# Key planes of the quantised cross attention laid over all 128 partitions

### What is the reference?

```python
q = (x @ Wq + bq).reshape(1, B * N, H, hd)
kv = (cond @ Wkv + bkv).reshape(1, -1, 2, H, hd)
k, v = (kv[:, :, 0], kv[:, :, 1])
q = _fq_sym(q * scale, axis=-1)      # after the transposes to (1, H, rows, hd)
k = _fq_sym(k, axis=-1)
v = _fq_sym(v, axis=2)
attn = jnp.einsum('bhqd,bhkd->bhqk', q, k)
attn = jax.nn.softmax(attn.astype(jnp.float32), axis=-1)
attn = _fq_unsigned(attn, axis=-1)
out = jnp.einsum('bhqk,bhkd->bhqd', attn, v)
```

### What was edited?

The stored planes are laid out plane by plane, so that the 64 channels of a pair of heads are neighbours. In the buffer, planes 0 and 1 of a pair together fill 128 partitions (kA, 2,048 keys), and plane 2 fills 128 partitions by holding the range's first 1,024 keys in the lower half and its last 1,024 in the upper (kB). A range so takes 6 KB of a partition for 8, and the ring has four. A load is four DMAs of 64 partitions in place of one of 96. The query matrix of a pair is now block diagonal, 128 x 128, repeated for both halves of the rows; a bank of scores is a matmul of 128 rows and one of 64 rows, both 128 columns wide, accumulated in PSUM. Seven ranges are issued before the stage, and the zeroing is gone.

```diff
-        self.qT = self.sb(ctx, "qT", [P, H, C], BF16)
+        self.qT = self.sb(ctx, "qT", [P, NP, P], BF16)
-        self.kT3_d = nc.dram_tensor("kT3_d", [D, 3, KEYS], BF16, kind="Internal").ap()
+        self.kT3_d = nc.dram_tensor("kT3_d", [3, D, KEYS], BF16, kind="Internal").ap()
...
-                loads.go_on(sp, range(loads.RING, 2 * loads.RING - 1))
+                loads.go_on(sp, range(loads.RING, loads.STORED_EARLY))
                 kv.sync_stored(sp, kv.EVENTS)
-                loads.go_on(sp, range(2 * loads.RING - 1, 2 * loads.RING))
+                loads.go_on(sp, range(loads.STORED_EARLY, loads.RING + loads.EARLY_RANGES))
...
-                        if n < len(BEFORE):
-                            loads.zero(act, j - events[0], N_ZERO)
...
-                for part in range(3):
-                    last = nc.vector.tensor_copy(q3[:, :, part:3 * HD:3], heads[0:C])
+                by_head = q[:].rearrange("p (a u d) -> p u a d", u=2, d=HD)
+                for u in range(2):
+                    lanes = slice(u * C, (u + 1) * C)
+                    for side in range(2):
+                        rows = side * 2 * HD + u * HD
+                        last = nc.vector.tensor_copy(q3[lanes, :, rows:rows + HD], by_head[lanes, u])
...
-    RING = 3
+    RING = 4
+    EARLY_RANGES = 3
+    STORED_EARLY = 5
...
-    EARLY = RING * RANGE // BANK
+    EARLY = EARLY_RANGES * RANGE // BANK
...
-        self.kT = self.ring_words.bitcast(BF16).rearrange("p (i u k) -> p i u k", i=self.RING, u=2)
+        words = self.RING * self.RANGE // 2
+        ring = env.common[:, KEYS:KEYS + words + words // 2].bitcast(BF16)
+        self.kA = ring[:, 0:2 * words].rearrange("p (i k) -> p i k", i=self.RING)
+        self.kB = ring[:, 2 * words:].rearrange("p (i k) -> p i k", i=self.RING)
...
     def load_keys(self, sp, n):
-        p, r = divmod(n, self.NR)
-        k0, k1 = self.RANGES[r]
-        src = self.env.kT3_d[p * 2 * HD:(p + 1) * 2 * HD].rearrange("(u d) a k -> (d a) u k", u=2)[:, :, k0:k1]
-        sp.dma_start(self.kT[0:3 * HD, n % self.RING, :, 0:k1 - k0], src).then_inc(self.k_loaded[n % self.RING], 16)
+        (p, r), i = divmod(n, self.NR), n % self.RING
+        (k0, k1), half, rows = self.RANGES[r], self.RANGE // 2, slice(p * 2 * HD, (p + 1) * 2 * HD)
+        for a in range(2):
+            sp.dma_start(self.kA[a * 2 * HD:(a + 1) * 2 * HD, i, 0:k1 - k0], self.env.kT3_d[a, rows, k0:k1]).then_inc(self.k_loaded[i], 16)
+        for a in range(2):
+            b0, b1 = k0 + a * half, min(k0 + (a + 1) * half, k1)
+            if b0 < b1:
+                sp.dma_start(self.kB[a * 2 * HD:(a + 1) * 2 * HD, i, 0:b1 - b0], self.env.kT3_d[2, rows, b0:b1]).then_inc(self.k_loaded[i], 16)
+            else:
+                sp.sem_inc(self.k_loaded[i], 16)
...
-        i, at = (p * self.NR + k0 // self.RANGE) % self.RING, k0 % self.RANGE
-        for u in range(2):
-            last = self.env.nc.tensor.matmul(dst[u * C:(u + 1) * C, 0:n], self.env.qT[:, 2 * p + u, :], self.kT[:, i, u, at:at + n], start=True, stop=True)
-        return last
+        i, at, half = (p * self.NR + k0 // self.RANGE) % self.RING, k0 % self.RANGE, self.RANGE // 2
+        side = slice(at // half * 2 * HD, (at // half + 1) * 2 * HD)
+        self.env.nc.tensor.matmul(dst[:, 0:n], self.env.qT[:, p, :], self.kA[:, i, at:at + n], start=True, stop=False)
+        return self.env.nc.tensor.matmul(dst[:, 0:n], self.env.qT[side, p, :], self.kB[side, i, at % half:at % half + n], start=False, stop=True)
...
-                        for n in range(2 * RING, NP * NR):
+                        for n in range(RING + loads.EARLY_RANGES, NP * NR):
```

More of the change, by code:

```diff
@@ L295, in sync @@
             for a in range(3):
-                sp.dma_start(kT3_d[:, a, :].rearrange("(g p) k -> p g k", p=P)[:, :, g * GT * P:g * GT * P + self.width(g)],
+                sp.dma_start(kT3_d[a].rearrange("(g p) k -> p g k", p=P)[:, :, g * GT * P:g * GT * P + self.width(g)],
                              self.k3[:, g % 2, a, :, 0:self.width(g)]).then_inc(self.k_stored[g % 2], 16)
@@ L1305, in quantised_queries @@
         q, s, inv = sb("q", [P, D]), sb("s", [P, H]), sb("inv", [P, H])
-        q3 = sb("q3", [C, H, P], BF16)
+        q3 = sb("q3", [P, NP, P], BF16)
         w_loaded, q_full, q3_ready, qT_full, qT_ready, step = sem("w_loaded"), sem("q_full"), sem("q3_ready"), sem("qT_full"), sem("qT_ready"), sem("step")
         misc, q_ps, qT_ps = env.bank[5:8]
-        N_ZERO = sum(BEFORE)
         def early_chunks(k):
@@ L1351, in _ @@
                 dst = qT_ps.bitcast(BF16)
-                for h in range(H):
-                    last = nc.tensor.transpose(dst[:, h * C:(h + 1) * C], q3[:, h], env.identb[0:C, 0:C])
+                for p in range(NP):
+                    last = nc.tensor.transpose(dst[:, p * P:(p + 1) * P], q3[:, p], env.identb[:])
                 last.then_inc(qT_full, 1)
@@ L1359, in _ @@
                             pe.wait_ge(qT_ready, 1)
-                            pe.wait_ge(loads.first_zeroed, N_ZERO)
                         loads.early_scores(pe, m)
@@ L1376, in _ @@
                 act.wait_ge(qT_full, 1)
-                nc.scalar.copy(qT[:].rearrange("p h n -> p (h n)"), qT_ps.bitcast(BF16)).then_inc(qT_ready, 1)
+                nc.scalar.copy(qT[:].rearrange("p a n -> p (a n)"), qT_ps.bitcast(BF16)).then_inc(qT_ready, 1)
                 others(3)
@@ L1450, in __init__ @@
         self.first_scores = env.common[:, 0:KEYS]
-        self.ring_words = env.common[:, KEYS:KEYS + self.RING * self.RANGE]
-        self.kT = self.ring_words.bitcast(BF16).rearrange("p (i u k) -> p i u k", i=self.RING, u=2)
+        words = self.RING * self.RANGE // 2
+        ring = env.common[:, KEYS:KEYS + words + words // 2].bitcast(BF16)
+        self.kA = ring[:, 0:2 * words].rearrange("p (i k) -> p i k", i=self.RING)
+        self.kB = ring[:, 2 * words:].rearrange("p (i k) -> p i k", i=self.RING)
@@ L1453, in __init__ @@
         self.k_loaded = [sem(f"k_loaded{i}") for i in range(self.RING)]
-        self.first_zeroed, self.early_full, self.early_out = sem("first_zeroed"), sem("early_full"), sem("early_out")
+        self.early_full, self.early_out = sem("early_full"), sem("early_out")
         self.early_banks = env.bank[5:7]
     def load_keys(self, sp, n):
-        p, r = divmod(n, self.NR)
-        k0, k1 = self.RANGES[r]
-        src = self.env.kT3_d[p * 2 * HD:(p + 1) * 2 * HD].rearrange("(u d) a k -> (d a) u k", u=2)[:, :, k0:k1]
@@ L1463, in keys_ready @@
     def keys_ready(self, pe, n):
-        pe.wait_ge(self.k_loaded[n % self.RING], 16 * (n // self.RING + 1))
+        pe.wait_ge(self.k_loaded[n % self.RING], 64 * (n // self.RING + 1))
     def score(self, dst, p, k0, n):
-        i, at = (p * self.NR + k0 // self.RANGE) % self.RING, k0 % self.RANGE
-        for u in range(2):
-            last = self.env.nc.tensor.matmul(dst[u * C:(u + 1) * C, 0:n], self.env.qT[:, 2 * p + u, :], self.kT[:, i, u, at:at + n], start=True, stop=True)
-        return last
+        i, at, half = (p * self.NR + k0 // self.RANGE) % self.RING, k0 % self.RANGE, self.RANGE // 2
@@ L1495, in early_scores_out @@
                                          accum_out=self.env.first_max[:, m:m + 1]).then_inc(self.early_out, 1)
[L1497 to L1502, removed]
 def cross_attention(env, loads, delta_weights):
```

### What does the profiler show before the change?

One profiled execution on the slowest core, in us unless ns is written; L12 is line 12 of the kernel. 1 busy time (PEld: TensorE's weight loads), 2 busy tenths in 40 slices (PEclk: granted clock), 3 DMA queues, 4 the chain that ended last, 5 costly groups with the idle time before them and its releaser, 6 DMA issues. The chain is left out here.

```text
span 1463.3 us, 19049 instructions; the slowest of 8 cores (1433.1 to 1463.3 us)
## 1 busy us (share of the span) xinstructions
PE 1231.6 (84%) x6707; PEld 803.6 (55%) x6707; DVE 948.5 (65%) x2001; ACT 521.2 (36%) x821; POOL 536.1 (37%) x457
## 2 busy tenths in 40 slices
PE   5899999999999989998799999566666675698857
PEld 3486685665766767566566666133444352265622
DVE  3676577575786885487655568577667672477841
ACT  2242232332423423232222234145666671541001
POOL 2353344443445544344344444254444431051200
PEclk9788899999999999998899999556878888898979
DMA  8899999999989675236999957989999968898000
GB/s 242 211 226 209 218 222 211 239 217 269 198 159 216 142 192 138 66 99 168 273 212 252 273 136 163 198 229 238 238 235 240 255 183 211 277 314 257 1 4 4
DMA packets 262605, 286.56 MB, mean 196 GB/s; under 512 B 32296, under 2 KB 196648, under 8 KB 262384
## 3 DMA queue, kind: packets, MB, share of 16 engines
q1 hardware_dynamic: 248832, 259.12, 74.9%
q10 hardware_dynamic: 13680, 26.23, 6.4%
HBM read 219.61 MB, written 65.71 MB: 195 GB/s over the span
## 5 line engine op out<-in xcount | busy, mean ns | idle before, releaser
L318 PE MATMUL banks<-kv_w_hi,kv_ctxT_hi 128*128 128x512 f32 x808 | 346.4, 429 | 23.2 <-POOL kv_ctxT_lo L392 16.0
L318 PE MATMUL banks<-kv_w_hi,kv_ctxT_lo 128*128 128x512 f32 x808 | 326.9, 405 | 0.0
L318 PE MATMUL banks<-kv_w_lo,kv_ctxT_hi 128*128 128x512 f32 x808 | 326.4, 404 | 0.0
L408 POOL TENSOR_TENSOR kv_kd<-kv_kn,kv_ks 128x512 f32<-128x512 f32 (+1 forms) x101 | 106.1, 1051 | 343.6 <-DVE kv_kn L453 343.6
L318 PEld LDWEIGHTS banks<-kv_w_hi,kv_ctxT_hi 128*128 128x128 f32 x808 | 159.2, 197 | 89.9 <-issue 61.8
L392 POOL TENSOR_TENSOR kv_ctxT_lo<-kv_ctxT,kv_ctxT_hi 128x512 fp32r<-128x512 f32 (+1 forms) x101 | 135.3, 1340 | 155.7 <-ACT kv_ctxT_hi L354 149.4
L318 PEld LDWEIGHTS banks<-kv_w_hi,kv_ctxT_lo 128*128 128x128 f32 x808 | 158.7, 196 | 36.2
L318 PEld LDWEIGHTS banks<-kv_w_lo,kv_ctxT_hi 128*128 128x128 f32 x808 | 159.8, 198 | 28.9 <-issue 1.0
L1650 POOL TENSOR_TENSOR ca_values<-ca_values,ca_v_scale_inv 128x1088 f32<-128x1088 f32 (+1 forms) x48 | 120.4, 2514 | 143.4 <-DMA ca_values<-v_d 131.6
L385 ACT CAST kv_k<-kv_r 128x512 bf16<-128x512 f32 (+1 forms) x101 | 62.1, 615 | 302.3 <-DVE kv_r L461 302.3
L1470 PE MATMUL banks<-common,qT 128*64 128x512 bf16 (+1 forms) x416 | 86.6, 509 | 90.1 <-DMA common<-kT_d 70.4
(11 more groups left out here) (398 smaller groups left out, 1891.7 us busy)
## 6 DMA issues: line engine op xcount, KB each, us to landing
kT_d<-kv_k SPq DMA_DIRECT2D x150, 256.0 KB, 9.6
common<-kT_d SPq DMA_DIRECT2D x48, 768.0 KB, 11.5
kv_ctxT<-ctxT SPq DMA_DIRECT2D x50, 512.0 KB, 9.4
v_d<-kv_values SPq DMA_DIRECT2D x50, 512.0 KB, 10.4
common<-ctxT SPq DMA_DIRECT2D x24, 1024.0 KB, 15.7
common<-ctx ACTq DMA_DIRECT2D x48, 512.0 KB
ca_values<-v_d SPq DMA_DIRECT2D x40, 544.0 KB, 9.4
common<-L_ffn_Wg SPq DMA_DIRECT2D x8, 1024.0 KB, 11.1
```

What stands on the lines that cost most here:

```text
L318: last = self.env.nc.tensor.matmul(bank, a[:, c, :], b[:, c, f], start=c == 0 and m == 0, stop=c == ND - 1 and m == 2)
L408: nc.gpsimd.tensor_tensor(self.kd[j % 2][0:n, :].rearrange("p (h d) -> p h d", h=H), self.kn[j % 2][0:n, :].rearrange("p (h d) -> p h d", ...
```

### How fast was the old version?

| what | value |
| --- | --- |
| times of two runs | 1461.7 and 1560.73 us |
| time of the profiled execution | 1465.11 us |
| its span, slowest core (6) | 1463.3 us |
| spans of the 8 cores | 1433.1 to 1463.3 us |
| PE, DVE, ACT, POOL busy | 84%, 65%, 36%, 37% of the span |
| score matmuls (L1470) | 416, from 912.2 to 1189.5 us |
| their idle time before, put down to key loads | 70.4 us |
| key loads | 48 of 768 KB, 8 of 195 KB |
| value loads | 40 of 544 KB, 8 of 480 KB |

### What was predicted before the run?

The prediction took DMA to bound the last attention: 39 us from faster key loads plus 1 from preloading, less 12 and 2 of PE work, made 26 us off 1461.7, so 1436 us, 8 times in 10 between 1402 and 1466.

### Faster or slower?

The edit cost 1.4% of the run time.

The changed kernel took 1486.25 us (median of 11 runs) beside 1462.71 us before (median of 10). The ratio is 1.0135, with a 95% interval of 1.0078 to 1.0192: slower by about 20 us, and the interval leaves out 1. The forecast was 26 us faster.

The account below looks back on a forecast made before the run.

Parts of the forecast that it names:

- DMA bounds the stage before: Last attention, about 925 to 1190 us: DMA share 0.98 over 180 us, PE working 118.67 us, at 241 GB/s.
- Keys over 128 partitions move at about 330 GB/s: Key loads inside the last attention, 34.6 MB: 105 us at 330 GB/s for 144 at 240, 39 us less.
- Four passes a chunk take 0.85 us at full clock and 1.7 at half: Score matmuls of a chunk, 512 columns a pass: up from 0.55 and 0.99 us, adding 29 to 69 us of PE work.
- 12 us of the added TensorE work come through: Last attention: most added PE work fits into waits for keys; half-clock steps need about 3.1 us, so 12 us show.
- the 14 us of the sum: Added PE work that shows: 12 us in the last attention, 2 us for early chunks scored in a stage PE fills.
- The strongest other way: Last attention: memory, not partitions, limits keys to 240 GB/s; added PE work shows for 15 us, about 1477 us.

### Why was the prediction wrong?

The main cause of the slowdown is the second score matmul, over 64 of the array's 128 rows and alternating with one over 128. It keeps TensorE at half clock for long stretches, and there a step of one chunk takes 3.44 us where it took 2.39, so TensorE and no longer the loads (2.7 us a step) set the pace. The kernel before had half clock too, for shorter times, but its step at half clock stayed under the pace of the loads. Run over all 128 rows, with nothing else changed, it left a kernel that was 0.64% faster than before (0.9936, 0.9909 to 0.9963) in place of 1.35% slower, at a clock of 0.86 to 0.92 in that stage of the profiled execution instead of 0.50 to 0.81. Over the whole span, in the runs behind the two ratios, the mean clock was 0.932 instead of 0.904. Put into the kernel before, with that kernel's own loads, scored by two accumulated matmuls a bank, the 64 rows made it 1.97% slower (1.0197, 1.0107 to 1.0286), where 128 rows had left it unchanged (0.9996).

Why the clock stays down is open in part. The changed kernel with its four score matmuls of a chunk ordered as two of 128 rows and then two of 64 took 0.9916 of the time before (0.9846 to 0.9986), at a clock of 0.82 to 0.90, so the 64 rows alone do not hold it. The kernel before with all score matmuls over 64 rows has as few changes of row count and stayed at 0.50 to 0.61, so the alternation alone is not it either.

Step by step:

- *DMA bounds the stage before.* Right. The two accumulated matmuls over 128 rows added TensorE time to the kernel before, and it did not move.
- *Keys over 128 partitions move at about 330 GB/s in place of 240, worth 39 us.* This is the first step that failed. Over 30 us at a full DMA share and at full clock, a core of the changed kernel moved 244 GB/s. With the new loads and half of the score matmuls left out, TensorE's work was out of the way, and the kernel took 0.9989 (0.9942 to 1.0036) of the time before, at 223 to 250 GB/s. The reading behind the 330 was four slices of 1 us, 326 to 413 GB/s, one burst near the start of the stage; it was put down to the 128 partitions of the values without a steady stretch to confirm it. A faster rate at a full share exists: after the stage a core loaded weights at 409 GB/s over 10 us. But laying the keys over 128 partitions did not bring them to it. What layout, ring and preload bring together is the 0.64% of the run over 128 rows, about 9 us; with the second matmul left out no gain shows (0.9989). The Trainium skill (DMA: Bandwidth & Descriptors, Where 436 GB/s comes from) says that for transfers between HBM and SBUF the HBM side binds and not the ports of the SBUF. The unmoved rate agrees in direction, but no run here shows which part of the memory system was the limit.
- *Four passes a chunk take 0.85 us at full clock and 1.7 at half.* Failed in size: they took 1.27 and 2.16. 0.85 and 1.7 hold where all matmuls have 128 rows (0.22 and 0.42 us each). Where 128 and 64 rows alternate, each takes about 0.11 us more. The Trainium skill (TensorEngine Tiling (Array Packing), Key Properties) says that a change of the tiling mode drains the engine; the trace agrees, with these 0.11 us at each change.
- *12 us of the added TensorE work come through, in half-clock stretches.* Right in place, far too small, and the second step that failed. It was priced with the clock of the kernel before, as if the new matmuls had no say in it. They had: a core of the changed kernel was busy for all of 125 us and stayed at half clock, while two full matmuls a bank, on the old loads or the new, came with a clock of 0.85 and more. Beside the kernel with 128 rows in both, the 64 rows cost about 29 us (1.35% and 0.64%), against the 14 us of the sum for all the added TensorE work. The Trainium skill (TensorE: Matmul & The Clock Gate, What's actually happening) says that the throttle is released by activity, by how busy the engine has recently been. Busy as the profile counts it did not order the clocks here: a core busy 100% of those 125 us had half clock, and one of the kernel before, busy 66% of 180 us, had 0.81. The measurement decides.
- *The strongest other way: the keys stay at 240 GB/s and the PE work shows for 15 us, 1477 us.* This is near to what happened, but for another reason. The same number of passes at full rows cost nothing that could be measured. It is the form of one of the two matmuls, beside the other, that cost the 20 us.

### What carries over to other kernels?

Before an operand is split so that a matmul fills only part of the array's rows, ask what it does to the clock, and price it at half clock: if the loop's step there is longer than what bounds the loop, the engine then sets the pace for as long as the clock stays down. Where such a matmul is needed, put those with the same row count together: here the order of four matmuls was worth about 2% (1.0135 against 0.9916, each to the kernel before), for the same work. And take a rate from a steady stretch of the trace, not from one burst of a few slices.

### What did the runs show of the hardware?

- TensorE that is busy all the time can stay at half clock: 125 us on end on core 0 of the changed kernel, and a clock of 0.50 over the whole stretch on all cores when the score matmuls were cut to 64 columns as well.
- The granted clock went with the form and the order of the matmuls, at the same number of columns issued a bank. With two of 128 rows it was 0.85 to 0.92 on both layouts, with one of 128 and one of 64 alternating 0.50 to 0.81, with these grouped by row count 0.82 to 0.90, with both of 64 rows 0.50 to 0.61.
- Matmuls that alternate between 128 and 64 rows start about 0.11 us later each, at either clock: 0.54 us for 0.42, and 0.32 for 0.22.
- More TensorE work can cost nothing, or raise the clock: two full passes a bank for two half-wide ones side by side raised it from between 0.73 and 0.81 to between 0.85 and 0.91, and the kernel took as long as before.
- At a full DMA share one core moved 244 GB/s over 30 us of loading keys and values beside seven other cores, and 409 GB/s over 10 us of loading weights in transfers of 2,048 KB, when most of the others moved less than in the stage. 96 or 128 partitions for the keys made no difference that could be measured.
